# A statically planned transformer kernel on 8 cores: transfer times in the planner, any two banks for a score unit, new urgencies

### Which function is being tuned?

```python
for l in range(4):                        # h is (2, 1024, 128): 16 heads of 8
    xn = _ln(h, ln1_w[l], ln1_b[l])
    # in _attn:
    scores = jnp.einsum('bhqd,bhkd->bhqk', q, k)
    rel = jnp.einsum('bhqd,ld->bhql', q + u[None, :, None, :], r)
    scores = (scores + _rel_shift(rel, S, S)) * HEAD_DIM ** (-0.5)
    scores = jnp.where(mask[None, None], NEG, scores)
    p = jax.nn.softmax(scores, axis=-1)
    ctx = jnp.einsum('bhqk,bhkd->bhqd', p, v).transpose(0, 2, 1, 3).reshape(B, S, D_MODEL)
    h = h + ctx @ Wo.T + bo
    fn = _ln(h, ln2_w[l], ln2_b[l])
    ff = jax.nn.gelu(fn @ W1[l].T + b1[l], approximate=False) @ W2[l].T + b2[l]
    h = h + ff
...
# then 8 experts, all computed, gated by the top 2, and one that is shared
h = jax.nn.gelu(jnp.einsum('btd,efd->btef', x, W1) + b1)
y = jnp.einsum('btef,edf->bted', h, W2) + b2
acc = acc + jnp.einsum('bted,bte->btd', y, gates)
```

### What was edited?

Transfer times in the planner, any two banks, new urgencies.

The planner's stages for transfers get issue times (`ISSUE` for each transfer) and, by `ring_time`, a time on a shared ring that queues them; landings are set anew. Exponentials, and maxima, that follow one another on their engine overlap in the plan by OVERLAP. A score unit takes two neighbouring banks if these come free within APART (100 ns) of the time at which the two earliest banks are free; otherwise it takes those two. Where the two don't lie side by side, the exponential is issued as two, one for each bank, and the plan adds TWO_PARTS (95 ns). All entries of SOONER are changed, so every engine's order is another one. The products and the amount of data moved stay the same.

```diff
+APART, TWO_PARTS = 100, 95
-LANDING = {"first": 900, "shift": 2000, "store": 3300, "load": 4000}
+ISSUE = 540
+LANDING = {"first": 900, "shift": 1040, "store": 1500, "load": 2400}
+RING_START, RING_END = 700, 1200
+TRANSFERS = ("first", "table", "rot", "late", "wa", "wd", "we", "store", "load", "shift")
...
-SOONER = {("act", "a"): 5673, ("act", "copy"): 72015, ("act", "d"): 52405, ("act", "exp"): -68016,
...
+SOONER = {("act", "a"): 20084, ("act", "b2"): 988, ("act", "copy"): -7718, ("act", "d"): -554,
...
         if self.engine == other.engine:
-            return 0 if self.engine == "pe" else 30
+            in_turn = self.name[0] == other.name[0] in ("max", "score")
+            return 0 if self.engine == "pe" else -OVERLAP[self.engine] if in_turn else 30
...
+def ring_time(name):
+
+    if name[0] in ("store", "load"):
+        slots = Q_SLOTS * has_queries(name[1]) * query_columns(name[1]) if name[0] == "load" or name[2] == "q" else 0
+        keys = K_SLOTS * len(block_tiles(name[1])) * P if name[0] == "load" or name[2] == "k" else 0
+        return (slots + keys) * (1.42 if name[0] == "load" else 1.1) / (1 + (name[0] == "load" and in_haste(name[1])))
+    return {"shift": 50, "we": 1500, "wd": 2500, "wa": 1000, "late": 4500, "rot": 1500}.get(name[0], 0)
...
-        add("sp", ("load", k, half), 400, ("sp", ("store", k, "k")), has_queries(k) and ("sp", ("store", k, "q")), last,
+        add("sp", ("load", k, half), HALVES * (1 + has_queries(k)) * 450, ("sp", ("store", k, "k")), has_queries(k) and ("sp", ("store", k, "q")), last,
...
-        add("sp", ("shift", q), 150, ("dve", ("top", q)), ("sp", ("shift", q - 1)))
+        add("sp", ("shift", q), 2 * ISSUE, ("dve", ("top", q)), ("sp", ("shift", q - 1)))
...
             side = min(((b, b + 1) for b in range(BANKS - 1)), key=lambda pair: max(map(freed_at, pair)))
-            return side
+            if max(map(freed_at, side)) <= max([at, *map(freed_at, free)]) + APART:
+                return side
+            return sorted(free)
...
+                stages[stage.bank, stage.name].ns += TWO_PARTS * (stage.name[0] == "score" and half and b != stage.at[0] + 1)
...
+        if stage.data:
+            ring[engine] = max(ring[engine], at + RING_START) + stage.data
...
+            if stage.data and stage.lag(other) > 30:
+                other.ready = max(other.ready, ring[engine] + RING_END)
...
-            nc.scalar.activation(dst, src, ACT.Exp, scale=exp_scale).then_inc(act_took, 1)
+            runs = [(0, HALVES)] if high == low + 1 else [(0, 1), (1, HALVES)]
+            for a, b in runs:
+                src = banks[:, low:high + 1, :] if high == low + 1 else banks[:, (low, high)[a]:(low, high)[a] + 1, :]
...
+                last = nc.scalar.activation(dst, src, ACT.Exp, scale=exp_scale)
+            last.then_inc(act_took, 1)
```

More of the change, by code:

```diff
@@ L264 @@
 MOST = {"act": 4, "dve": 3}
+APART, TWO_PARTS = 100, 95
 TO_READER, TO_ARRAY, TO_OTHER, NEW_SHAPE, NEW_TABLE = 260, 160, 70, 95, 1283
 OVERLAP = {"act": 95, "dve": 80}
-LANDING = {"first": 900, "shift": 2000, "store": 3300, "load": 4000}
+ISSUE = 540
+LANDING = {"first": 900, "shift": 1040, "store": 1500, "load": 2400}
+RING_START, RING_END = 700, 1200
+TRANSFERS = ("first", "table", "rot", "late", "wa", "wd", "we", "store", "load", "shift")
 SLACK = {"pe": 300, "act": 200, "dve": 300, "pool": 300, "sp": 300}
-SOONER = {("act", "a"): 5673, ("act", "copy"): 72015, ("act", "d"): 52405, ("act", "exp"): -68016,
[L273 to L276, removed]
[4 rows of a table removed]
-          ("pool", "mask"): 28772, ("sp", "first"): 7495, ("sp", "late"): 20873, ("sp", "load"): -29445,
-          ("sp", "out"): -10832, ("sp", "rot"): 3015, ("sp", "shift"): -8358, ("sp", "store"): -17920,
-          ("sp", "table"): 3759, ("sp", "wa"): 1024, ("sp", "wd"): 14140, ("sp", "we"): 4898}
+SOONER = {("act", "a"): 20084, ("act", "b2"): 988, ("act", "copy"): -7718, ("act", "d"): -554,
+          ("act", "exp"): 30963, ("act", "gates"): -1858, ("act", "gelu"): -47, ("act", "high"): -4528,
+          ("act", "score"): -29805, ("act", "up"): 7821, ("act", "x2"): -2360, ("dve", "a"): 775,
+          ("dve", "choose"): 3025, ("dve", "context"): 3356, ("dve", "d"): -1391, ("dve", "input"): 1938,
+          ("dve", "logits"): -4693, ("dve", "router"): -1868, ("dve", "top"): -2591, ("dve", "x"): -49312,
[3 rows of a table added]
+          ("pool", "d"): -2197, ("pool", "low"): -11611, ("pool", "mask"): 3016, ("sp", "first"): -5107,
+          ("sp", "late"): 18033, ("sp", "load"): -148, ("sp", "out"): -7437, ("sp", "rot"): -8156,
+          ("sp", "shift"): -1219, ("sp", "store"): 10063, ("sp", "wa"): -3947, ("sp", "wd"): -4871,
+          ("sp", "we"): 2936}
 class Stage:
@@ L291, in __init__ @@
         self.banks = HALVES if name[0] in ("max", "score") else 1
-        self.at, self.held = [], []
+        self.at, self.held, self.data = [], [], 0
     def readers(self):
@@ L301, in lag @@
     def lag(self, other):
-        if self.engine == "sp":
-            return 30 if other.engine == "sp" and other.name[0] != "load" and self.name[0] != "shift" \
+        if self.name[0] in TRANSFERS:
+            return 30 if other.name[0] in TRANSFERS and other.name[0] != "load" and self.name[0] != "shift" \
                 else LANDING.get(self.name[0], 1500)
         if self.engine == other.engine:
-            return 0 if self.engine == "pe" else 30
+            in_turn = self.name[0] == other.name[0] in ("max", "score")
+            return 0 if self.engine == "pe" else -OVERLAP[self.engine] if in_turn else 30
         if self.engine == "pe":
@@ L365, in all_stages @@
             add("dve", ("x", b), n * 720 + 2000, ("sp", ("table",)), ("dve", ("x", 1) if b == 2 else ("x_centre",)))
-    for name in (("rot",), ("shift", 0), ("wd", 0), ("late",), ("wa", 1), ("wd", 1)):
-        add("sp", name, 300, ("sp", ("load", 0, 1)))
+    for name, n in ((("rot",), 1), (("wd", 0), 5), (("late",), 9), (("wa", 1), 2), (("wd", 1), 5)):
+        add("sp", name, n * ISSUE, ("sp", ("load", 0, 1)))
     for l in range(2, L):
-        add("sp", ("wa", l), 200, ("act", ("a", of_layer(l - 2)[-1], "v")))
-        add("sp", ("wd", l), 400, ("dve", ("d", steps_of(l - 2)[-1], "down")))
+        add("sp", ("wa", l), 2 * ISSUE, ("act", ("a", of_layer(l - 2)[-1], "v")))
+        add("sp", ("wd", l), 5 * ISSUE, ("dve", ("d", steps_of(l - 2)[-1], "down")))
     for e in range(EXPERTS):
-        add("sp", ("we", e), 100, ("act", ("score", e, 0, 0, 0)), ("sp", ("wd", 1)), e and ("sp", ("we", e - 1)))
+        add("sp", ("we", e), ISSUE, ("act", ("score", e, 0, 0, 0)), ("sp", ("wd", 1)), e and ("sp", ("we", e - 1)))
     for k in range(PROJECTIONS):
@@ L380, in all_stages @@
         expert_stages(add, full, slot)
-    return stages
+    for (engine, name), stage in stages.items():
+        stage.data = ring_time(name)
+    return stages
+def ring_time(name):
[4 more added lines that the diff above has]
+    return {"shift": 50, "we": 1500, "wd": 2500, "wa": 1000, "late": 4500, "rot": 1500}.get(name[0], 0)
 def a_stages(add, full, k):
@@ L431, in a_stages @@
     if has_queries(k):
-        add("sp", ("store", k, "q"), 300, ("pool", ("low", k, "q")), (low_engine(k, "rel"), ("low", k, "rel")),
+        add("sp", ("store", k, "q"), (3 + in_haste(k)) * ISSUE, ("pool", ("low", k, "q")), (low_engine(k, "rel"), ("low", k, "rel")),
             k and ("sp", ("store", before, "k")))
-    add("sp", ("store", k, "k"), 200, (low_engine(k, "k"), ("low", k, "k")),
+    add("sp", ("store", k, "k"), 2 * ISSUE, (low_engine(k, "k"), ("low", k, "k")),
         ("sp", ("store", k, "q")) if has_queries(k) else ("sp", ("store", before, "k")))
@@ L458, in quad_stages @@
     if q:
-        add("sp", ("shift", q), 150, ("dve", ("top", q)), ("sp", ("shift", q - 1)))
+        add("sp", ("shift", q), 2 * ISSUE, ("dve", ("top", q)), ("sp", ("shift", q - 1)))
     else:
-        add("sp", ("shift", q), 150, ("dve", ("top", q)), ("sp", ("load", 0, 1)))
+        add("sp", ("shift", q), 2 * ISSUE, ("dve", ("top", q)), ("sp", ("load", 0, 1)))
     for u in range(n_units(k)):
@@ L582, in plan @@
     holder = [None] * BANKS
+    ring = dict.fromkeys(orders, 0)
     def start(stage):
@@ L886, in bank_of, with halves_of @@
             return banks[:, BANKS_AT[(*use[:2], use[2] - 1)][1], :]
-        def pair_of(*use):
-            low, high = BANKS_AT[use]
-            return banks[:, low:high + 1, :]
+        def halves_of(*use):
+            return [banks[:, b, :] for b in BANKS_AT[use]]
         def free_bank(pe, *use):
@@ L1388, in pe_score @@
             heads = unit_groups(k, u)[i]
-            out = pair_of("score", k, s, u, i)
+            outs = halves_of("score", k, s, u, i)
             if u == 0 and i == 0:
@@ L1399, in pe_score @@
                     rows_ = of_half(half, ROWS)
-                    mm = nc.tensor.matmul(out[:, half, at * n:(at + 1) * n], key_columns(rows_, s, m, x, par),
```

(16 more changed lines are left out.)

### Where does the old version spend its time?

How to read it: one execution, slowest core, us unless ns; L and a number is a source line. 1 busy time by engine, 2 the same in 40 slices (tenths; PEclk the granted TensorE clock), 3 DMA queues, 4 the chain that set the end, 5 groups by cost and what they waited for, 6 DMA issues and landing times.

```text
span 607.3 us, 15361 instructions; the slowest of 8 cores (598.1 to 607.3 us)
## 1 busy us (share of the span) xinstructions
PE 502.3 (83%) x5812; PEld 266.8 (44%) x5812; DVE 448.3 (74%) x1194; ACT 387.7 (64%) x573; POOL 184.3 (30%) x429
## 2 busy tenths in 40 slices
PE   3065989988799798698979969979999757899977
PEld 2042433444354354253434434434534444445967
DVE  8577799889679769759968867869596367794341
ACT  2124467766777677567776757747888734578873
POOL 0223333335323525505333243606036320020000
PEclk9767889999989989899989979979999975999998
DMA  7695022010600410400440031130100131000000
GB/s 178 149 267 147 3 67 83 3 36 28 165 3 20 114 43 24 134 1 2 130 99 4 27 107 49 50 84 2 37 2 2 36 98 44 27 3 3 1 6 5
DMA packets 33086, 34.68 MB, mean 57 GB/s; under 512 B 8125, under 2 KB 27366, under 8 KB 32598
## 3 DMA queue, kind: packets, MB, share of 16 engines
q1 hardware_dynamic: 33014, 33.71, 21.0%
HBM read 23.20 MB, written 10.29 MB: 55 GB/s over the span
## 4 chain that ended last, share of the span: by engine, by line
PE 48%; DVE 13%; ACT 11%; DMA 10%; issue 8%; POOL 5%; SPq 4%; ACTq 0%; DVEq 0%; POOLq 0%
PE bank_pv L1455 13%; PE banks L1400 7%; ACT probs L1428 7%; PE banks L1312 6%; DVE top L1344 4%; PE banks L1219 4%; PE banks L1214 4%; DMA k_scratch<-split_k 2%; PE banks L1591 2%; PE banks L1597 2%; DMA q_stack<-neg_top 2%; DMA k_second<-k_scratch 2%; DMA k_third<-k_scratch 2%; PE banks L1077 2%; DMA k_first<-k_scratch 1%
## 5 line engine op out<-in xcount | busy, mean ns | idle before, releaser
L1344 DVE TENSOR_REDUCE top<-banks 128x1 f32<-128x512 f32 (+2 forms) x496 | 284.6, 629 | 65.8 <-PE banks L1319 37.9
L1428 ACT ACTIVATE probs<-banks 128x1024 f32<-128x1024 f32 (+2 forms) x288 | 244.6, 883 | 113.5 <-PE banks L1400 98.1
L1455 PE MATMUL bank_pv<-probs,values 128*18 128x256 f32 (+2 forms) x2304 | 157.6, 364 | 2.5 <-POOL probs L1434 2.0
L1434 POOL TENSOR_SCALAR_AFFINE_SELECT probs<-probs 128x512 f32<-128x512 f32 x96 | 60.7, 637 | 213.6 <-ACT probs L1428 213.4
L1312 PE MATMUL banks<-k_first,q_stack 56*128 56x512 f16 (+3 forms) x416 | 75.3, 381 | 35.5 <-DMA k_first<-k_scratch 17.1
L1400 PE MATMUL banks<-q_stack,k_first 58*128 58x256 f16 (+3 forms) x704 | 73.6, 287 | 20.6 <-DMA q_stack<-neg_top 10.0
L1455 PEld LDWEIGHTS bank_pv<-probs,values 128*18 128x18 f32 x2304 | 49.1, 99 | 51.9 <-issue 31.1
L1312 PEld LDWEIGHTS banks<-k_first,q_stack 56*128 56x128 f16 x416 | 19.9, 98 | 85.6 <-issue 36.4
L1400 PEld LDWEIGHTS banks<-q_stack,k_first 58*128 58x128 f16 x704 | 26.3, 98 | 59.6 <-ACT probs L1428 22.0
L1319 PE MATMUL banks<-ident,mask_b 64*128 64x64 bf16 (+1 forms) x576 | 37.5, 210 | 0.0
L1319 PEld LDWEIGHTS banks<-ident,mask_b 64*128 64x128 bf16 x576 | 28.7, 103 | 7.7 <-issue 1.7
(11 more groups left out here) (158 smaller groups left out, 684.9 us busy)
## 6 DMA issues: line engine op xcount, KB each, us to landing
we<-in_we SPq DMA_DIRECT2D x9, 512.0 KB, 4.5
q_scratch<-split_q SPq DMA_DIRECT2D x11, 256.0 KB, 2.8
q_stack<-q_scratch SPq DMA_DIRECT2D x12, 224.0 KB
k_scratch<-split_k SPq DMA_DIRECT2D x8, 256.0 KB, 3.7
w<-in_wd SPq DMA_DIRECT2D x8, 256.0 KB, 4.8
k_scratch<-split_k SPq DMA_DIRECT2D x16, 128.0 KB, 2.0
q_stack<-q_scratch SPq DMA_DIRECT2D x4, 448.0 KB
k_first<-k_scratch SPq DMA_DIRECT2D x6, 256.0 KB
```

The costliest lines, as they stand in the source:

```text
L1344: nc.vector.reduce_max(dst[:, half * HM + heads[0]:half * HM + heads[0] + len(heads), qt], bank_of("max", q, i)[:, 0:len(heads) * n].rearr ...
L1428: nc.scalar.activation(dst, src, ACT.Exp, scale=exp_scale).then_inc(act_took, 1)
L1434: nc.gpsimd.affine_select(out=tile, in_=tile, compare_op=ALU.is_ge, fill=0.0, base=0, pattern=[[0, G], [1, P]], channel_multiplier=-1).the ...
L1455: last = nc.tensor.matmul(bank_pv[r % len(bank_pv)][32 * g:32 * g + 2 * V_COLS, first + lo:first + hi], values[:, par, x, s // 2 * G + g, ...
```

### What were the times without the change?

| | before |
|---|---|
| time, median of 3 runs | 604.98 us (603.65 to 608.91) |
| the profiled execution's own time | 609.28 us |
| its span, slowest core (all cores) | 607.3 us (598.1 to 607.3) |
| busy: PE, DVE, ACT, POOL | 502.3, 448.3, 387.7, 184.3 us |
| chain that ended last: PE, DVE, ACT, DMA, issue | 48%, 13%, 11%, 10%, 8% |
| granted TensorE clock, mean of that core | 0.912 of full speed |

### What was predicted before the run?

The prediction took TensorE to bound the kernel, busy 104.50 of 120 us between 180 and 300 us. It summed 10.6 + 4 - 3 - 3 = 8.6 us of gain to 596.4 us, said 597, range 587 to 608.

### Faster or slower?

New time over old: 0.9579, so faster.

The kernel after takes 579.68 us, the median of 4 runs (579.1 to 585.55), against 606.8 us before in the same comparison. The ratio is 0.9579, with a 95% interval of 0.9499 to 0.9659: 4.2% faster. The forecast was 597 us, with a range of 587 to 608.

A forecast was written before the change was run, and what follows sets the result against it.

The forecast's parts named there:

- the clock's term: Granted clock, 0.94 between 180 and 300 us: falls a little as TensorE is kept busier, costing 3 us.
- Transfer waits: TensorE's waits for k_first after the start, shift row, k_third and k_second: 26.5 us, 40% filled, gaining 10.6 us.
- Bank waits: Score products waiting for a bank an exponential still reads: 12.2 us in 25 waits, a third gone, gaining 4 us.
- The price of two exponentials: On ScalarE: 170 ns per split, 96 of 288 units split, 16 us, mostly in idle time; 3 us on the path.
- The start: The 14.3 us wait for k_first at kernel start: not counted, as nothing else can be ordered ahead.
- The strongest way to the other side: Modelled durations miss the chip's, transfer waits return elsewhere, half the splits cost 8 us on the path: about 613 us.

### Why was the prediction wrong?

It forecast 597 us and a gain of 8.6 us; measured were 579.7 us and 27 us. The direction was right, and the two kinds of wait that it named did shrink. The largest faults are the sign of the clock's term, the size of the waits that go, and that the new urgencies got no term at all.

**The main cause.** The planner had reckoned 8.2 to 8.8 us from the first store of a projected block to the landing of its load; the trace of before has 11.4 to 12.3 us for it in four blocks (and 17.5 us in a fifth, planned at 9.1). The corrected plan has 10.9 to 11.7 us (and 18.0). With the right durations the long waits of TensorE for loads vanish (30.8 us to 0.7 us in all, 14.3 of them at the start, where other waits replace them), and with the new durations alone the kernel takes 596.5 us. The other 17 us come from any two banks together with the new urgencies: with the new durations and only one of the two, the kernel takes 595.2 us (banks) or 603.5 us (urgencies). With the orders of after kept and only the banks put back to neighbours it takes 595.8 us. The planner's own forecasts say the same when it is run by itself: 594.4 us with the new durations alone and 574.3 us for the kernel after, where the chip's slowest core took 594.5 and 577.9 us. For the kernel before, with the old durations, it forecast 583.1 us and the chip took 607.3. "New durations" are the transfers' times together with the overlap of exponentials or maxima in turn, which no run took apart; that the loads' times are what counts is read from the waits.

**The new urgencies: no term.** The prediction priced transfers and banks as separate terms, and the urgencies not at all. The runs show that they do not add: beside the new durations free banks alone are worth 1 us, the new urgencies alone cost 7 us, and both together give 17.

**The clock: counted -3 us, and it was a gain of about 9 to 11.** The prediction let the granted clock fall as TensorE gets busier. It rises. Between 60 and 460 us of the trace of before it falls behind each wait of 2.7 us or more, and only once elsewhere (0.83 from 80 to 90 us); here are three slices of 10 us, the first with a load wait of 3.8 us (length, busy PE, PEld, DVE, ACT and POOL with their counts, granted clock, DMA share, GB/s):

```profile
350.00:360.00 10.00, 5.76 (x66) 2.63 (x66) 5.79 (x15) 4.12 (x7) 4.17 (x15) 0.83 0.50 140
360.00:370.00 10.00, 9.38 (x80) 4.50 (x82) 6.90 (x15) 6.47 (x11) 4.12 (x6) 0.66 0.01 2
370.00:380.00 10.00, 8.89 (x106) 4.57 (x98) 8.73 (x23) 8.63 (x10) 3.70 (x15) 1.00 0.25 75
```

TensorE is busy 5.76 of 10 us, and in the next slice, busy 9.38, it runs at 0.66, which is a mix of its two levels, 1.2 and 2.4 GHz. The same slices after:

```profile
350.00:360.00 10.00, 9.04 (x120) 5.04 (x116) 8.58 (x22) 9.32 (x13) 3.39 (x13) 1.00 0.29 72
360.00:370.00 10.00, 9.88 (x122) 4.90 (x121) 9.41 (x19) 7.23 (x13) 7.37 (x12) 1.00 0.20 56
370.00:380.00 10.00, 9.37 (x136) 4.15 (x138) 9.54 (x22) 9.36 (x19) 2.59 (x4) 1.00 0.37 90
```

The kernel with the new orders and neighbouring banks tells which idle time costs clock. This is its stretch from 60 to 460 us:

```profile
60.00:460.00 400.00, 357.72 (x4410) 172.23 (x4410) 331.55 (x769) 290.50 (x361) 155.65 (x350) 0.98 0.18 51
```

It is idle 42.3 us there, nearly as long as before (400 - 354.26 = 45.7), but without the load waits, and its clock is 0.98, not 0.94. All eight kernels fit: in this stretch the slowest core is granted 0.97 to 0.99 in the five that were planned with the new durations, and 0.94 to 0.95 in the three planned with the old (on all cores 0.97 to 1.00 and 0.94 to 0.98). Over the whole span the same matmuls are busy 493.1 us instead of 502.3 with the new orders on neighbouring banks. But what of this a kernel keeps depends on the rest of its order. On the mean of eight cores TensorE is busy 498.5 us before, 493.5 with the new durations alone, 490.6 with the new orders on neighbouring banks and 489.1 after; with the new durations and only any two banks, or only the new urgencies, it is busy 497.9 and 499.1 us, though no wait for a load is over 0.6 us there. So the 9 us are not shown to be the load waits' alone. That the waits set the clock is read from these rows; no run took one wait out alone.

The Trainium skill, "TensorE: Matmul & The Clock Gate", Part 1, puts it so: "the default state is throttled, and activity releases the throttle." The slices above agree: 0.66 behind the wait, 1.00 one slice later.

**Transfer waits: 40% of 26.5 us, or 10.6 us, taken as filled; nearly all were.** The loads' 16.5 us outside the start fell to 0.7, the shift row's 10.0 to 5.0: 20.8 us of 26.5. The five load waits of 2.7 to 3.8 us outside the start were all of one kind, a plan 2.6 to 3.7 us too short in four cases and 8.4 in one; such a fault is mended in every place at once.

**Bank waits: a third of 12.2 us, or 4 us, taken as gone.** They fell by 8.7 us, to 3.5, and with the new orders held the free banks are worth 14.2 us of idle time: with neighbours only, score products wait 13.5 us for exponentials and 11.2 us for maxima, with any two 3.5 and 2.7. The prediction counted only the waits on ScalarE; but a pair of neighbours can also hang on a bank that VectorE holds. Idle time fell by 18.5 us in all, less than these waits together, as others came: those at the start, and those of max products for maxima, 4.0 to 7.5 us.

**The price of two exponentials: 170 ns each, 16 us on ScalarE, 3 us on the path.** 115 units were split, more than the 96 taken, and ScalarE's exponentials are busy 5.3 us longer in all, 46 ns for each on the mean of three sizes. The 170 ns are twice the duration of a half less that of the whole, for the largest size; but two that follow one another overlap. Here are the two halves of such a unit in the kernel after (start us, both together us, in brackets the idle time before):

```profile
276.81 1.09 ACT L1454 ACTIVATE probs<-banks 128x512 f32<-128x512 f32 x2 [0.52 <-PE banks L1423]
```

They take 1.09 us, and one exponential of 128x1024 takes 1.03: 60 ns more. What the splits cost on the path no run shows.

**The start** was rightly left out: the wait of 14.3 us for the first keys is gone, but others of 12.1 and 8.0 us stand in its place, and TensorE is busy 26.30 us in the first 60 us before, and 25.44 after.

**The strongest way to the other side**, a planner whose durations miss the chip's, did not come: the new plan is 3.6 us shorter than the chip's span, the old one was 24.2 us shorter. With the old durations and all else new, the kernel takes 616.4 us, 1.5 to 2.4% slower than before.

### What carries over to other kernels?

In a kernel whose order is planned, compare each chain of transfers in the plan with the same chain in the trace; where the plan is some 3 us short for one block after another, the repair is worth the waits and the clock that TensorE loses behind each. Compare the plan's own length with the chip's span too: once the two agree to within 1%, as here with the new durations, the plan forecasts a change of orders or banks to a few us. Of these waits of TensorE, count one of some 3 us above its own length, and many short ones at their length. Judge a table of priorities only with the planner that it is used in: half of such a change can be worth nothing or less.

### What did the runs show of the hardware that was not expected?

- From 60 to 460 us, 45.7 us of idle time went with a granted clock of 0.94 where it held load waits of 2.7 to 3.8 us, and 42.3 us with 0.98 where it held none.
- Between 100 and 450 us the kernel after is granted 0.97 to 1.00 in each 50 us, on a chip with all eight cores at work and TensorE busy 92 to 95% of each.
- Two exponentials of 128x512, one after the other, take 1.09 us together and one of 128x1024 takes 1.03, so a split costs 60 ns, though the rows give 603 and 1028 ns for one, a difference of 178 ns. The Trainium skill, "ScalarE: Activation LUTs", section "What ACT_TABLE_LOAD costs", has successive ones overlap by about 93 ns, which makes 85 ns as an estimate. The trace agrees in direction; its overlap is somewhat longer (2 x 603 - 1090 = 116 ns), and the measured 60 ns decides.
- Four loads of keys (2 x 128 KB) landed 3.9 to 6.0 us after their issue. Where the 512 KB load of expert weights was issued 1.5 and 2.9 us ahead of them (at 350.63 and 198.04 us) it took 5.4 and 6.0 us, where it was issued 3.4 us ahead (246.68) 3.9 us, and with none ahead 4.2 us. The Trainium skill, "DMA: Bandwidth & Descriptors", section "Queues, rings and completion order", has descriptors consumed in ring order on each DMA engine, which would put the key load behind the weights. These four cases do not settle it; no run moved the weights alone.
